# Forty identity products behind the packing product of both mixtures of experts

## The diff under test

Behind the packing product of each mixture, 40 products of the first 128 half-precision columns of the identity's words with themselves go to TensorE. They write a PSUM bank that the mixture's tiles write again later. Nothing reads their results and they signal nothing; they stand ahead of the waits for the first tile.

```diff
@@ stage_single, TensorE
                 nc.tensor.matmul(ps_words, e_half[:, :], pack[:, :], start=True, stop=True).then_inc(packed, 1)
+                half_words = ident[:, :].bitcast(BF16)[:, 0:P]
+                for i in range(40):
+                    nc.tensor.matmul(psH[1][:, i % NF], half_words, half_words, start=True, stop=True)
@@ stage_pairs, TensorE
                 nc.tensor.matmul(ps_words, both[:, :], pack[:, :], start=True, stop=True).then_inc(packed, 1)
+                half_words = ident[:, :].bitcast(BF16)[:, 0:P]
+                for i in range(40):
+                    nc.tensor.matmul(psT[:, i % 2], half_words, half_words, start=True, stop=True)
```

## What the kernel has to compute

```python
def _L0_ffn_ref(x, gate_w, w1, b1, w2, b2):
    ...
    router_probs = jax.nn.softmax(x_flat @ gate_w, axis=-1)
    expert_idx = jnp.argmax(router_probs, axis=-1)
    ...
    for e in range(NUM_EXPERTS):
        h = jax.nn.gelu(x_flat @ w1[e] + b1[e], approximate=False)
        y = h @ w2[e] + b2[e]
        out = out + jnp.where(expert_idx == e, expert_w, 0.0)[:, None] * y

def _L1_ffn_ref(x, Wr, br, W1, W3, W2):
    routing_weights, expert_indices = jax.lax.top_k(logits, TOP_K)
    ...
    h = jax.nn.silu(gate) * up
    y = jnp.einsum('besi,eih->besh', h, W2)
    out = jnp.einsum('bse,besh->bsh', c, y)
```

## The kernel as it stood

| | |
|---|---|
| time, median of 3 runs | 902.11 us (898.78 to 1181.06) |
| profiled execution, its time and its span | 900.64 us, 898.6 us |
| TensorE busy, of the span | 640.8 us (71%) |
| mean granted TensorE clock | 0.839 |
| packing product, first and second mixture | at 359.13 and 681.39 us |

### One profiled run, no edit

How to read it: one execution, slowest core, us unless ns; L and a number is a source line. 1 busy time by engine, 2 the same in 40 slices (tenths; PEclk the granted TensorE clock), 3 DMA queues, 4 the chain that set the end, 5 groups by cost and what they waited for, 6 DMA issues and landing times. The chain is left out here.

```text
span 898.6 us, 38911 instructions
## 1 busy us (share of the span) xinstructions
PE 640.8 (71%) x16116; PEld 475.5 (53%) x16116; DVE 442.3 (49%) x1380; ACT 326.6 (36%) x745; POOL 333.4 (37%) x610
## 2 busy tenths in 40 slices
PE   5777106999967652788843888999626988998981
PEld 4565005888867652687741456776512544444441
DVE  3664440333323487255550444566285666666653
ACT  4555001222212131455522253444203555545541
POOL 3577201222217403567756332000023344444422
PEclk9788556999986785899975898999656999999995
DMA  3000232222219006544521000000052323332420
GB/s 102 8 15 20 77 93 65 71 84 80 80 56 313 1 1 96 162 137 151 168 75 41 20 24 18 4 4 4 3 95 72 92 88 92 96 90 87 98 68 0
DMA packets 64973, 64.01 MB, mean 71 GB/s; under 512 B 12719, under 2 KB 54494, under 8 KB 64608
## 3 DMA queue, kind: packets, MB, share of 16 engines
q1 hardware_dynamic: 59648, 52.68, 19.6%
q0 software_dynamic: 5216, 9.87, 5.4%
HBM read 20.50 MB, written 11.93 MB: 36 GB/s over the span
## 5 line engine op out<-in xcount | busy, mean ns | idle before, releaser
L2020 PE MATMUL e_psH<-wac,e_xT 128*64 x184 | 90.4, 614 | 4.9 <-DVE e_up_w L2228 2.7
L2022 PE MATMUL e_psH<-e_up_w,e_xT 128*64 128x512 f32 x184 | 90.5, 615 | 0.0
L1965 POOL DMA_INDIRECT e_row<-xe_dram,e_read_at x46 | 44.7, 971 | 87.1 <-DVE spare L2211 64.2
L1970 POOL DMA_INDIRECT out<-spare,e_write_at x46 | 47.1, 1025 | 49.0 <-ACT spare L2097 38.6
L2041 PE MATMUL e_psY<-vb,e_hT 128*64 x368 | 50.8, 282 | 15.5 <-issue 14.5
L598 POOL TENSOR_TENSOR tb<-tinv,mb 128x128 f32<-128x128 f32 x68 | 25.9, 403 | 90.5 <-PE d_psZ L615 80.9
L1365 ACT ACTIVATE e_hT<-e_psH,e_b 128x128 f32<-128x128 f32 x156 | 44.7, 369 | 37.3 <-PE e_psH L1321 32.2
L1277 POOL DMA_INDIRECT e_row<-xe_dram,e_read_at x39 | 38.8, 995 | 40.1 <-DVE spare L1436 25.6
L2041 PEld LDWEIGHTS e_psY<-vb,e_hT 128*64 128x64 f32 x368 | 39.7, 138 | 24.6 <-issue 24.6
L1321 PE MATMUL e_psH<-e_xT,e_up_w 128*128 128x128 f32 x312 | 44.1, 286 | 9.7 <-issue 8.2
L2044 PE MATMUL e_psY<-e_down_w,e_hT 128*64 128x128 f32 x368 | 50.9, 282 | 0.0
(11 more groups left out here) (370 smaller groups left out, 1779.7 us busy)
## 6 DMA issues: line engine op xcount, KB each, us to landing
e_down_w<-vb SPq DMA_DIRECT2D x92, 128.0 KB
e_up_w<-wa SPq DMA_DIRECT2D x39, 256.0 KB
xe_dram<-xe SPq DMA_DIRECT2D x2, 2080.0 KB, 13.5
vk_now<-vk SPq DMA_DIRECT2D x17, 192.0 KB
kq_now<-kq SPq DMA_DIRECT2D x32, 96.0 KB, 1.9
outs_dram<-spare SPq DMA_DIRECT2D x39, 64.0 KB
gk_now<-gk SPq DMA_DIRECT2D x17, 128.0 KB
r<-in_L_attn_hidden_states SPq DMA_DIRECT2D x8, 256.0 KB, 5.0
```

Of the source, the lines that this page charges most:

```text
L1965: pool.indirect_dma_start(out=row[g % ROWS][:, :], out_offset=None, in_=x_dram, in_offset=bass.IndirectOffsetOnAxis(ap=read_at[:, g:g + 1] ...
L1970: pool.indirect_dma_start(out=out, out_offset=bass.IndirectOffsetOnAxis(ap=write_at[:, g:g + 1], axis=0), in_=z[:, g], in_offset=None, bou ...
L2020: nc.tensor.matmul(psH[g % 2][0:HALF, j], xT[g % 2][:, 0:HALF], wac[:, bass.ds(who[0][j], 1)].rearrange("p a f -> p (a f)"), start=True, s ...
L2022: mm = nc.tensor.matmul(psH[g % 2][HALF:P, j], xT[g % 2][:, HALF:P], up_w[g % 2][j][:, :], start=True, stop=True)
```

## Timing with the edit

The kernel now needs 1.5% more time.

The kernel became slower: 914.71 us against 901.37 us, both medians; the ratio is 1.0154, with a 95% interval of 1.0122 to 1.0187. One execution of each kernel lies far above the rest (1181.06 and 1075.6 us) and takes no part in that ratio.

The account below looks back on a forecast made before the run. TensorE was not taken as the limit around the change: it waits for rows. About 1 us gained in the first mixture, partly lost to later waits, and a draw in the second gave 0.5 us gained of 902: 901.3 us, range 896.5 to 906.

Parts of the forecast that it names:

- The price of the products: Ahead of the first transpose: 0.12 us per product at half clock, 40 take 4.8 us, or 4 if the clock rises.
- The lateness of the first transpose: On TensorE behind the 40 products: 1.2 us late in the first mixture, 3.2 us in the second.
- What follows it: First up products behind the transpose: about 0.6 us late in the first mixture, about 1.6 us in the second.
- the time stayed within 2%: Whole kernel: time within 2% of the kernel before, chance 0.97.
- The gain from the clock: Up products: first group 1.12 instead of 1.91 us in the first mixture; roughly 1.7 us saved in the second.
- The rival named for the slower side: Both mixtures: products cost like float32 records at half clock, 9.6 us each; about 917 us; over 2% slower: 0.02.

## Looking back

### Why the prediction was wrong

**The price of the products: right.** An estimate of 0.12 us each, 4 to 4.8 us for 40; they took 3.87 and 4.17 us. The Trainium skill's page "TensorE: Matmul & The Clock Gate", section "Wait — 56ns, not 53.3ns?", gives 106.7 ns from start to start for 128 columns at the low clock; the trace agrees: after the change the 40 products started 0.107 us apart until the clock rose. It also says that the distance never drops below about 25 ns however few the columns are; the 40 products of 8 columns in 1.23 us, 31 ns each, agree.

**The lateness of the first transpose: near.** The forecast was 1.2 us in the first mixture and 3.2 us in the second; counted from the packing product it was 0.8 and 3.1 us.

**What follows it: here the prediction failed.** It let the next steps come as soon as the transpose ended: "the up products about 1.6 us late" in the second mixture. They came 8.4 us late, 11.9 instead of 3.5 us behind the packing product. The missing term is the time from the end of the transpose to the moment when ScalarE learns of it: about 0.3 us before the change, 6.1 us after it. In the first mixture it was 1.4 us for the transpose and 2.3 us for the first up group. The 1.6 us was too small even without that term: with 10 wide products in place of the 40, which left no wait, the up products of the second mixture came 2.7 us late. That the time stayed within 2% (1.54%), as was forecast, owes nothing to this step.

**The main cause of the loss** is that wait. The 40 products are 80 short instructions with their weight loads; together with the row of eight gathers that GpSimd issues at the same time they hold back TensorE's signals, and in the second mixture TensorE, VectorE and ScalarE stood for 6 us, until 2.3 us behind the end of the eighth gather. Three runs show it. With the same array time in 10 products of 512 columns, and the gathers as they were, the signal came within 0.1 us and the time was that of the kernel before (ratio 1.0017). With 40 products of 8 columns, which take 1.2 us in all, the signal of the second mixture was 8.3 us late and nearly the full loss was there (ratio 1.0129). With the 40 products unchanged, but the gathers from the third on kept back until two transposes had signalled, the signal came within 0.1 us in both mixtures, and about two thirds of the loss was gone (ratio 1.0056 instead of 1.0154). What is left there fits up products at 1.2 GHz in the second mixture and a third gather 1.80 us too late in the first. So neither the columns, nor the clock, nor the number of products alone makes the wait; many short instructions and the gathers together do. The weight loads are not needed for it (4.8 us instead of 6.1 in the second mixture, in one run that kept them back). Nor is it the loading of code: with 80 products of 8 columns TensorE stopped and started from 687 to 696 us, and the queues that fetch instructions moved nothing from 667 to 699 us. By what path the gathers hold the signals stays open, and no run shows whether an execution without a recorded trace would wait.

**The gain from the clock: the mechanism is there, and the wait ate it.** The forecast was that the first up products would run at full clock. After the change the clock rose near the end of the second mixture's products, but TensorE then stood for 6 us, the clock fell, and the up products took 1.11 us as before; in the first mixture the first up group took 1.53 us, between the two levels. With the 10 wide products they took 0.64 us in the second mixture, and the first group 1.12 us in the first. VectorE's first result then came 0.5 us earlier than before in the first mixture (11.97 against 12.51 us behind the packing product) and 1.1 us later in the second (8.97 against 7.89 us): 0.5 us lost in all, where 0.5 us gained was forecast.

**The rival named for the slower side** gave 917 us, near the 914.7 us measured, but only by luck: it had the products cost 9.6 us per mixture. They cost 3.9 and 4.2 us; the rest is the wait.

### What to carry to other kernels

Filler work on TensorE is not free merely because its engine is idle: count its instructions, and ask what the other engines issue at that time. If filler is wanted, a few wide products do the same array time as many short ones: here 10 of them cost nothing that could be measured, where 40 cost 1.5%. When an engine waits for a product whose record has long ended and the profile names "remote" or "an unknown queue", doubt the moment of the signal and not the length of the product; fewer instructions there, or the other traffic moved, tells which it is.

### What the runs showed of the hardware that was not expected

- TensorE's signal can reach other engines microseconds after the product's record has ended: 8.3 us with 40 products of 8 columns, without any wait in the program.
- With 80 short products TensorE itself stops after 46 of them (57 in the first mixture), then takes one to five at a time, mostly 0.7 us or more apart. In the second mixture the last 20 ran in 0.69 us once the gathers were over.
- With the 80 short products, five of SyncE's first eight load issues in the second mixture stand 0.03 to 0.05 us ahead of one of TensorE's halting products. SyncE's 16 ALU_OP instructions around the first eight loads work on registers alone and took 0.037 us in the median, but up to 0.70 us already in the kernel before, and 0.043 us at most with the later gathers kept back. Some path that GpSimd's gathers share with the other engines is the likely place, but no run shows which. The Trainium skill's page "NOTIFIC — the notification-queue block", section "7.1 Overflow: three behaviours, one of which stalls the engine", describes an internal pipeline for notification records that pushes back instead of losing a record. No run here shows whether that is the place, or whether an execution that records nothing would wait at all.
- The kernel before has something alike in its steady course: from 715 to 870 us VectorE waits 16 times, 25.1 us in all, for the short down products, with "remote" as the releaser. Whether that is the same wait was not tried.
- The same 40 products behind the same packing product did not always raise the clock: after the change it rose while they still ran (mean 0.57 from 683.9 to 688.3 us), and with the later gathers kept back it stayed at 0.50 while they ran, in both mixtures. The up products behind them then ran at full clock in the first mixture (1.13 us for eight) and at 1.2 GHz in the second (1.11 us each).
